# Graph attention on one core: odd chunks' mask bytes moved by DMA copies in place of VectorE shifts, masks two pairs ahead, no T on ScalarE

## Chip, cores and metric

One Trainium2 chip, one NeuronCore. The metric is the time on the device in microseconds of one execution of the whole program (four graph layers). The time of a kernel is the median of its runs.

## What is computed

Three graph attention layers and one neighbour-sum layer on 4096 nodes with 512 features; after each, the residual is added and a layer norm taken. One mask (`adj`, 4096 x 4096, symmetric, about 1.6% ones) serves all. The attention of layer 0, cut to what matters:

```python
Wh   = jnp.einsum('ni,hio->hno', x, W)          # 8 heads of 64 (layers 0, 1), 4 of 128 (layer 2)
f1   = jnp.einsum('hno,ho->hn', Wh, a1)
f2   = jnp.einsum('hno,ho->hn', Wh, a2)
e    = jax.nn.leaky_relu(f1[:, :, None] + f2[:, None, :], 0.2)
e    = jnp.where(adj[None] > 0, e, NEG)
h    = jnp.einsum('hnm,hmo->hno', jax.nn.softmax(e, axis=-1), Wh)
```

Layer 1 adds an elu, layer 2 adds self loops and an elu, layer 3 is a matrix product plus a rank-one neighbour term.

## The kernel before

Since a leaky relu has two slopes, exp(leaky(f1_i + f2_j)) is a product of a factor of i and a factor of j, with one pair of factors where f1_i + f2_j is positive and another where it is negative. So attention needs, for each edge, only the sign of f1_i + f2_j. The kernel builds two 0-or-factor matrices per chunk of 128 source nodes j: S holds the factor of j where there is an edge and the sign is positive, T where there is an edge and the sign is negative. TensorE (PE) multiplies both with the value rows and accumulates in PSUM; the factors of i are applied when the sums are read.

**Tiles and loops.** Every layer has 16 blocks (`m`): a head `h` and a range of target nodes `i`, 2048 wide in layers 0 and 1 (two ranges, eight heads) and 1024 wide in layer 2 (four ranges, four heads). A block runs over all 32 chunks of j in four rounds (`jq`) of eight chunks (`u`), which are four pairs (`k`). PE makes for each S and each T of a chunk one group of 32 matmuls in layers 0 and 1 (16 column pieces, two value parts of 65 columns) and of 16 in layer 2 (8 pieces, two parts of 129 columns): 64 groups a block.

**A pair's way through the engines.** A pair shares one 16-bit word per (j, i): the even chunk's sign in the high byte, the odd chunk's in the low byte.
- ScalarE, `signs` (L1161 to 1166): two Sign activations, one for each byte, write `y[k]` (four buffers) from the f1 row that is broadcast to all partitions (`f1b`).
- VectorE, `masked` (L1201 to 1206): one AND of `y[k]`, as 32-bit words, with the packed adjacency bytes (`mask`).
- VectorE, `high_part` (L1219): from `y[k]` the S and the T of the even chunk (`matrices`, L1208 to 1217): S by "at least 256", T by "below 0". The low byte does not matter to either test.
- VectorE, `shift` (L1223 to 1228): `w` = `y[k]` shifted 8 bits left, so that the odd chunk's byte stands in the high byte. There are two `w` buffers.
- VectorE, `low_part` (L1230): S and T of the odd chunk from `w`. Of the eighth chunk (u = 7) VectorE makes S alone; ScalarE makes T (`t_part`, L1168 to 1173), a Relu of the shifted byte scaled by the negated factor (`ndelta`, which the preparing stages make at L431 and L894).

S and T have two buffers each (even and odd chunk), so that VectorE can be two chunks ahead of PE.

**Orders written by hand.** VectorE, `pair` (L1234 to 1241): high part, shift, mask of the next pair, low part. Around the end of a block (L1280 to 1295) the next block's first high part, shift and mask come first, then `read_sums` (L1243, two multiplies that read PSUM and wait for PE's last group), then `add_parts`, `invert` and `normalise` between the next pairs. ScalarE (L1175 to 1197) makes signs two pairs ahead (`AHEAD = 2`) and puts `t_part` of a round behind the first two signs of the next. SP, which issues all DMAs of this stage (L1125 to 1155), goes head by head: the last quarter of the next head's values (`next_values`), the next f1 row (`f1_load`), the store of the last block's result (`store`), then the three other quarters of the values as PE gets done with them.

**PE** (L1302 to 1329) begins each block with eight small zeroing matmuls (L1326) after the sums of the block before were read (`acc_read`), then waits for each S and T in turn; its semaphores `s_ready` and `t_ready` are one for each buffer.

Of the kernel before, what the change touches and what calls it, by code (L numbers as in the profile page):

```python
# [14 lines left out]
I32 = mybir.dt.int32  # L15
# [125 lines left out]
def load_and_prepare(nc, lay, number, x_in, w, a_src, a_dst, v_dram, f1_dram, cols, ident, adj, mask, ident_bf):  # L141
# [12 lines left out]
    f12, beta, ndelta, rowf = cols  # L154
# [8 lines left out]
    with ctx:  # L163
# [144 lines left out]
        def _(dve):  # L308
# [121 lines left out]
            dve.wait_ge(beta_ready, ONE + 1)  # L430
            nc.vector.tensor_scalar(ndelta[:, :, 0:H], beta[:, :, 1, 0:H], -1.0, None, ALU.mult).then_inc(rf_step, 1)  # L431
# [167 lines left out]
def prepare(nc, lay, number, x_in, attn, elu, w, a_src, a_dst, x_out, v_dram, f1_dram, cols, ident):  # L599
# [7 lines left out]
    f12, beta, ndelta, rowf = cols  # L607
# [5 lines left out]
    with ctx:  # L613
# [146 lines left out]
        def _(dve):  # L760
# [132 lines left out]
            dve.wait_ge(beta_ready, ONE + 1)  # L893
            nc.vector.tensor_scalar(ndelta[:, :, 0:H], beta[:, :, 1, 0:H], -1.0, None, ALU.mult).then_inc(rf_step, 1)  # L894
# [156 lines left out]
def attend(nc, lay, number, mask, v_dram, f1_dram, attn, cols, ident_bf):  # L1051


    H, D, VW, IB, NIB, CB, CPB = lay.H, lay.D, lay.VW, lay.IB, lay.NIB, lay.CB, lay.CPB
    f12, beta, ndelta, rowf = cols
# [8 lines left out]
    with ctx:  # L1064
# [12 lines left out]
        w = [sb(f"w{b}", [P, IB], I16) for b in range(2)]  # L1077
# [8 lines left out]
        low_byte = [t[:, :].bitcast(I8).rearrange("p (i k) -> p k i", k=2)[:, 1, :] for t in w]  # L1086
# [13 lines left out]
        start_at_one(nc, sems)  # L1100
# [6 lines left out]
        def _(sp):  # L1107
# [16 lines left out]

            def head(h, first, last):  # L1125
                for ib in range(NIB):
                    m = h * NIB + ib
                    if not (first and ib == 0):
                        if ib == 0:
                            next_values(h - 1, m - 1, ROUNDS - 1)  # L1130
                        if not (last and ib == NIB - 1):
                            for k in range(PAIRS):
                                sp.wait_ge(y_ready[k], ONE + 2 * ROUNDS * m)
                            if ib == NIB - 1:
                                f1_load(h + 1, 0, 0)
                            else:
                                f1_load(h, ib + 1, (ib + 1) % 2)
                        if ib == 0:
                            store(h - 1, NIB - 1, m - 1)
                        else:  # L1140
                            store(h, ib - 1, m - 1)
                    if ib == NIB - 1 and not last:
                        for q in range(ROUNDS - 1):
                            next_values(h, m, q)
# [647 lines left out]
```

## Time and profile before

| | us |
|---|---|
| median of the runs before | 4569.95 (4567.8 to 4571.62, 3 runs) |
| the profiled execution, whole | 4567.74 |
| its span, first to last instruction | 4565.9 |
| PE busy in the span | 3933.8 (86%) |
| VectorE (DVE) busy | 3914.8 (86%) |
| ScalarE (ACT) busy | 3201.8 (70%) |
| attention of layer 0, from its first zeroing matmul to that of the 16th block | 297.2 to 1403.8 |
| the same of layer 1 | 1717.4 to 2825.2 |
| the same of layer 2 | 3177.4 to 4152.0 |

The engines in the rows: PE is TensorE's matmuls, PEld its weight loads, DVE is VectorE, ACT is ScalarE, SPq is the SyncE queue that issues DMAs. A row of the timeline begins with the start and the length in us, merges equal neighbours (x32 is 32 of them) and has in brackets the idle time of the engine before it and what ended it. Neighbouring instructions of one engine overlap at their ends (a length of 0.75 us can have its follower 0.66 us later), and so do PE's groups, so that the pace is read from starts. Two rows of one timeline with "..." between them are not neighbours.

### The profile page before, as it was taken

The page shows a single profiled execution, that of the slowest core. Times are in us where ns is not written, and L with a number is a line of the kernel's source. Part 1 is how long each engine was busy: PE and PEld are TensorE (multiplying, and loading weights), DVE is VectorE, ACT ScalarE, POOL GpSimd, SP SyncE. Part 2 cuts the span into 40 slices and gives each one's busy share as a digit, 9 for nine tenths or more (in the row PEclk, how much of TensorE's full clock was granted, in tenths as well). Part 3 has the DMA queues.
Part 4 walks back from the last instruction along what each step waited for, and adds up shares of the span by engine and source line. Part 5 has one row for each costly group of instructions (what it writes and reads, how often), then busy time and mean ns, then how long its engine had stood idle before and what let it go on. Part 6 is the DMA issues. An engine that isn't in the chain of part 4 may idle for free. (4 is left out here: it accounts for less than half of the span.)

```text
span 4565.9 us, 200816 instructions
## 1 busy us (share of the span) xinstructions
PE 3933.8 (86%) x85794; PEld 3517.1 (77%) x85794; DVE 3914.8 (86%) x6165; ACT 3201.8 (70%) x2276; POOL 238.2 (5%) x104
## 2 busy tenths in 40 slices
PE   6979999999998679999999999586999999998680
PEld 3459989898998338999989998433999999998350
DVE  7889999999999879999999999795777777776657
ACT  4569989999997339999999999443655556554421
POOL 1310000000000240000000000042000000000000
PEclk9989999999999899999999999797999999999775
DMA  8941011101110641111111100353010010100625
GB/s 323 375 167 46 24 37 32 46 28 37 37 37 9 224 173 44 37 37 42 28 37 32 46 28 23 110 203 122 14 40 29 21 49 18 51 18 9 221 95 218
DMA packets 264766, 361.52 MB, mean 79 GB/s; under 512 B 79713, under 2 KB 178017, under 8 KB 252417
## 3 DMA queue, kind: packets, MB, share of 16 engines
q1 hardware_dynamic: 260480, 352.42, 22.6%
q10 hardware_dynamic: 4224, 8.39, 0.5%
q8 instruction: 26, 0.43, 0.0%
q14 instruction: 36, 0.29, 0.0%
HBM read 242.35 MB, written 118.42 MB: 79 GB/s over the span
## 5 line engine op out<-in xcount | busy, mean ns | idle before, releaser
L1165 ACT ACTIVATE y<-f1b,f 128x2048 int8<-128x2048 f32 (+1 forms) x1536 | 2492.3, 1707 | 99.3 <-DVE w L1227 67.5
L1316 PE MATMUL acc<-val,S 128*128 x40960 | 1841.9, 202 | 52.5 <-issue 15.0
L1316 PE MATMUL acc<-val,T 128*128 x40960 | 1786.8, 200 | 1.3 <-ACT T L1172 1.3
L1316 PEld LDWEIGHTS acc<-val,S 128*128 128x128 bf16 x40960 | 1656.3, 99 | 103.2 <-issue 88.8
L1316 PEld LDWEIGHTS acc<-val,T 128*128 128x128 bf16 x40960 | 1627.3, 99 | 1.8 <-issue 1.6
L1205 DVE TENSOR_TENSOR y<-y,mask 128x1024 int32<-128x1024 int32 (+1 forms) x768 | 798.2, 1039 | 37.0 <-ACT y L1165 36.9
L1172 ACT ACTIVATE T<-w,ndelta 128x2048 bf16<-128x2048 int8 (+1 forms) x192 | 328.4, 1711 | 544.3 <-PE acc L1316 367.8
L1212 DVE TENSOR_SCALAR S<-y,beta 128x2048 bf16<-128x2048 int16 (+1 forms) x768 | 506.7, 660 | 172.2 <-PE acc L1316 172.0
L1216 DVE TENSOR_SCALAR T<-y,beta 128x2048 bf16<-128x2048 int16 (+1 forms) x768 | 507.4, 661 | 134.7 <-PE acc L1316 134.3
L1212 DVE TENSOR_SCALAR S<-w,beta 128x2048 bf16<-128x2048 int16 (+1 forms) x768 | 504.8, 657 | 0.6 <-PE acc L1316 0.6
L1227 DVE TENSOR_SCALAR w<-y 128x1024 int32<-128x1024 int32 (+1 forms) x768 | 455.9, 594 | 0.0
L1216 DVE TENSOR_SCALAR T<-w,beta 128x2048 bf16<-128x2048 int16 (+1 forms) x576 | 379.7, 659 | 7.4 <-PE acc L1316 0.5
L979 POOL TENSOR_TENSOR vh<-vf,vh 128x1040 f16<-128x1040 f32 (+1 forms) x64 | 159.1, 2502 | 2712.7 <-ACT vh L938 2712.6
L1019 PE MATMUL pW<-w_sb,xT 128*128 128x512 f32 x512 | 232.1, 608 | 0.0
L1019 PEld LDWEIGHTS pW<-w_sb,xT 128*128 128x128 f32 x512 | 97.9, 196 | 123.5 <-issue 123.5
L1326 PE MATMUL acc<-ident_bf 128*128 128x2 bf16 x384 | 17.1, 165 | 199.8 <-DVE part L1249 138.4
L1326 PEld LDWEIGHTS acc<-ident_bf 128*128 128x128 bf16 x384 | 13.1, 99 | 206.3 <-issue 144.6
L938 ACT ACTIVATE vh<-vf 128x1040 f16<-128x1040 f32 (+1 forms) x64 | 69.2, 1082 | 118.9 <-DVE vf L833 115.8
L996 PE MATMUL pT<-ident,x 128*128 128x128 f32 x256 | 44.3, 329 | 112.5 <-DVE x L117 84.2
L1249 DVE TENSOR_TENSOR part<-acc,rowf 128x1040 f32<-128x1040 f32 (+1 forms) x96 | 114.1, 1229 | 21.5 <-PE acc L1316 21.5
L439 ACT ACTIVATE mask<-adj_words 128x1024 int16<-128x1024 bf16 x64 | 65.4, 1024 | 90.7 <-PE adj_words L559 90.1
L996 PEld LDWEIGHTS pT<-ident,x 128*128 128x128 f32 x256 | 34.7, 168 | 117.6 <-issue 116.2
(189 smaller groups left out, 2105.9 us busy)
## 6 DMA issues: line engine op xcount, KB each, us to landing
adj_raw<-in_adj SPq DMA_DIRECT2D x64, 1024.0 KB, 7.8
values<-vh SPq DMA_DIRECT2D x64, 520.0 KB, 3.0
val<-values SPq DMA_DIRECT2D x64, 520.0 KB, 3.9
f1b<-f_rows SPq DMA_DIRECT2D x32, 1024.0 KB, 5.2
attended<-part SPq DMA_DIRECT2D x48, 512.0 KB, 3.3
values<-vh SPq DMA_DIRECT2D x32, 516.0 KB, 2.7
val<-values SPq DMA_DIRECT2D x16, 1032.0 KB, 5.4
x<-in_x SPq DMA_DIRECT2D x16, 1024.0 KB, 8.9
```

The lines of the kernel that those rows point to most:

```text
L938: nc.scalar.activation(vh[s][:, :, :, 0, :], vf[s][:, :, :, :], ACT.Copy).then_inc(high_ready[s], 1)
L979: nc.gpsimd.tensor_tensor(vh[s][:, :, :, 1, :], vf[s][:, :, :, :], vh[s][:, :, :, 0, :], ALU.subtract)\
L996: last = nc.tensor.transpose(pT[c % 2][:, kc, :], x[:, b, c, kc * P:(kc + 1) * P], ident[:, :])
L1019: last = nc.tensor.matmul(pW[c][:, :], xT[:, b, c, kc, :], w_sb[:, kc, :], start=kc == 0, stop=kc == KC - 1)
L1165: nc.scalar.activation(sign_byte[k][:, 1 - byte, :], f1b[s][:, 0, :], ACT.Sign, bias=f12[:, U * jq + 2 * k + byte, bass.ds(H + h, 1)]).the ...
L1172: nc.scalar.activation(T[1][:, :], low_byte[(PAIRS - 1) % 2], ACT.Relu, scale=ndelta[:, U * jq + u, bass.ds(h, 1)])\
L1205: nc.vector.tensor_tensor(z, z, mask32[:, PAIRS * jq + k, bass.ds(ib * (IB // 2), IB // 2)], ALU.bitwise_and)\
L1212: nc.vector.tensor_scalar(S[b][:, :], words, 256.0, beta[:, U * jq + u, 0, bass.ds(h, 1)], ALU.is_ge, ALU.mult).then_inc(s_ready[b], 1)
L1216: nc.vector.tensor_scalar(T[b][:, :], words, 0.0, beta[:, U * jq + u, 1, bass.ds(h, 1)], ALU.is_lt, ALU.mult).then_inc(t_ready[b], 1)
L1227: nc.vector.tensor_scalar(w[k % 2][:, :].bitcast(I32), y[k][:, :].bitcast(I32), 8, -16711936, ALU.logical_shift_left, ALU.bitwise_and).the ...
L1249: nc.vector.tensor_tensor(part[:, k, :, :, :], acc[:, :, 0:CPB * 2 * D1].rearrange("p n (q k d) -> p k n q d", q=CPB, k=2)[:, k], rowf[:, ...
L1316: last = nc.tensor.matmul(acc[:, c // CPB, at:at + D1], M[u % 2][:, c * P:(c + 1) * P], val[:, U * jq + u, v0:v0 + D1], start=False, stop= ...
```

## The change

- `shift` goes. In its place SP copies `y[k]` to `w[k]` inside SBUF by a DMA, each partition's 2 x IB bytes to an address one byte higher (`move`), so that the odd chunk's byte lands in the high byte of the same word; the byte below it is the neighbour's, which the tests don't see. `w` has four buffers now, each one word longer, and the first word of each is cleared once.
- A copy waits for the mask of its pair (`z_ready`) and for the low T of the round before, the last reader of that `w` (`t_ready[2k + 1]`).
- SP's list is rewritten around the copies: each load and store stands behind a certain copy.
- VectorE masks two pairs ahead: `pair` is now mask of pair k + 2, high part, low part. The low part waits for the copy (`w_moved`).
- VectorE makes all eight T of a round. `t_part` and `ndelta` go.
- ScalarE makes signs three pairs ahead (`AHEAD = 3`); a pair's signs wait for the high T of the round before (`t_ready[2k]`) and for the copy that read `y[k]` (`w_moved`).
- `s_ready` and `t_ready` are one for each of the eight chunks of a round; `z_ready` starts at zero.

The diff, without the lines that only drop `ndelta`:

```diff
@@ attend: buffers and semaphores
-        w = [sb(f"w{b}", [P, IB], I16) for b in range(2)]
+        w = sb("w", [P, PAIRS, IB + 2], I16)
...
-        low_byte = [t[:, :].bitcast(I8).rearrange("p (i k) -> p k i", k=2)[:, 1, :] for t in w]
+        moved_from = [t[:, :].bitcast(I8) for t in y]
+        moved_to = [w[:, k, :].bitcast(I8)[:, 1:2 * IB + 1] for k in range(PAIRS)]
...
-        w_ready = [sem(f"w_ready{k}") for k in range(PAIRS)]
-        s_ready = [sem(f"s_ready{b}") for b in range(2)]
-        t_ready = [sem(f"t_ready{b}") for b in range(2)]
+        w_cleared = sem("w_cleared")
+        w_moved = [sem(f"w_moved{k}") for k in range(PAIRS)]
+        s_ready = [sem(f"s_ready{u}") for u in range(U)]
+        t_ready = [sem(f"t_ready{u}") for u in range(U)]
...
-        start_at_one(nc, sems)
+        start_at_one(nc, [s for s in sems if s not in z_ready])
@@ SP
+            def move(m, jq, k):
+                R = m * ROUNDS + jq
+                sp.wait_ge(z_ready[k], ONE + R)
+                sp.wait_ge(t_ready[2 * k + 1], ONE + R)
+                sp.dma_start(moved_to[k], moved_from[k]).then_inc(w_moved[k], 16)
...
+                    entry = ib == 0 and not first
+                    for jq in range(ROUNDS):
+                        for k in range(PAIRS):
+                            move(m, jq, k)
+                            if k == 0:
+                                if jq == 0 and entry:
+                                    next_values(h - 1, m - 1, ROUNDS - 2)
+                                if jq == 1 and ib > 0:
+                                    store(h, ib - 1, m - 1)
+                                if jq == 1 and entry:
+                                    store(h - 1, NIB - 1, m - 1)
+                                if jq >= 2 and ib == NIB - 1 and not last:
+                                    next_values(h, m, jq - 2)
+                            if jq == 0 and k == 1 and not (first and ib == 0) and not (last and ib == NIB - 1):
+                                for i in range(PAIRS):
+                                    sp.wait_ge(y_ready[i], ONE + 2 * ROUNDS * m)
+                                if ib == NIB - 1:
+                                    f1_load(h + 1, 0, 0)
+                                else:
+                                    f1_load(h, ib + 1, (ib + 1) % 2)
+                            if jq == 0 and k == PAIRS - 1 and entry:
+                                next_values(h - 1, m - 1, ROUNDS - 1)
@@ ScalarE
-            AHEAD = 2
+            AHEAD = 3
...
-                act.wait_ge(w_ready[k], ONE + R)
+                act.wait_ge(t_ready[2 * k], ONE + R)
+                act.wait_ge(w_moved[k], ONE + 16 * R)
...
-            def t_part(m, jq):
...
                 with act.Fori(1, ROUNDS) as jq:
-                    for k in range(AHEAD):
-                        signs(m, s, jq, k)
-                    t_part(m, jq - 1)
-                    for k in range(AHEAD, PAIRS):
+                    for k in range(PAIRS):
                         signs(m, s, jq, k)
@@ VectorE
-                if u < U - 1:
-                    dve.wait_ge(t_used[b], ONE + n)
-                    nc.vector.tensor_scalar(T[b][:, :], words, 0.0, beta[:, U * jq + u, 1, bass.ds(h, 1)],
-                                            ALU.is_lt, ALU.mult).then_inc(t_ready[b], 1)
+                dve.wait_ge(t_used[b], ONE + n)
+                nc.vector.tensor_scalar(T[b][:, :], words, 0.0, beta[:, U * jq + u, 1, bass.ds(h, 1)],
+                                        ALU.is_lt, ALU.mult).then_inc(t_ready[u], 1)
...
-            def shift(m, jq, k):
...
             def low_part(m, jq, k):
-                dve.wait_ge(w_ready[k], ONE + m * ROUNDS + jq + 1)
-                matrices(m, jq, 2 * k + 1, w[k % 2][:, :])
+                dve.wait_ge(w_moved[k], ONE + 16 * (m * ROUNDS + jq) + 16)
+                matrices(m, jq, 2 * k + 1, w[:, k, 0:IB])
+
+            def mask_ahead(m, jq, k, follows):
+
+                if k < PAIRS - 2:
+                    masked(m, jq, k + 2)
+                elif follows is not None:
+                    masked(*follows, k + 2 - PAIRS)
 
             def pair(m, jq, k, follows):
+                mask_ahead(m, jq, k, follows)
                 high_part(m, jq, k)
-                shift(m, jq, k)
-                if k < PAIRS - 1:
-                    masked(m, jq, k + 1)
-                elif follows is not None:
-                    masked(*follows, 0)
                 low_part(m, jq, k)
...
+            nc.vector.memset(w[:, :, 0:1], 0).then_inc(w_cleared, 1)
             masked(0, 0, 0)
+            masked(0, 0, 1)
...
                 rest_of(m, (m + 1, 0))
+                mask_ahead(m + 1, 0, 0, None)
                 high_part(m + 1, 0, 0)
-                shift(m + 1, 0, 0)
-                masked(m + 1, 0, 1)
                 read_sums(m)
                 low_part(m + 1, 0, 0)
                 add_parts(m)
+                mask_ahead(m + 1, 0, 1, None)
                 high_part(m + 1, 0, 1)
                 invert(m)
-                shift(m + 1, 0, 1)
-                masked(m + 1, 0, 2)
+                low_part(m + 1, 0, 1)
                 normalise(m)
-                low_part(m + 1, 0, 1)
-                pair(m + 1, 0, 2, None)
+                pair(m + 1, 0, 2, (m + 1, 1))
                 pair(m + 1, 0, 3, (m + 1, 1))
@@ PE
-                        pe.wait_ge(ready[u % 2], ONE + n + 1)
+                        pe.wait_ge(ready[u], ONE + R + 1)
```

## Rows read from the trace of the kernel before

**Rows 1.** Busy time by stretch: us, PE, PEld, DVE, ACT, POOL, PEclk, DMA share, GB/s.
```profile
297.20:1403.80 1106.60, 1036.54 (x30840) 1011.70 (x30840) 1088.68 (x1457) 1030.94 (x545) 0.00 (x0) 0.97 0.12 35
1717.40:2825.20 1107.80, 1037.72 (x30840) 1012.60 (x30840) 1089.15 (x1457) 1031.18 (x545) 0.00 (x0) 0.97 0.12 35
3177.40:4152.00 974.60, 925.79 (x15482) 921.30 (x15482) 705.58 (x1451) 570.38 (x542) 0.00 (x0) 0.97 0.09 29
```

**Rows 2.** Groups by line and form: xcount, busy us, mean ns, idle before it.
```profile
L1165 ACT ACTIVATE y<-f1b,f 128x2048 int8<-128x2048 f32 x1024 | 1951.9, 1992 | 17.0 <-DMA f1b<-f_rows 17.0
...
L1205 DVE TENSOR_TENSOR y<-y,mask 128x1024 int32<-128x1024 int32 x512 | 623.0, 1217 | 26.8 <-ACT y L1165 26.8
...
L1227 DVE TENSOR_SCALAR w<-y 128x1024 int32<-128x1024 int32 x512 | 349.1, 682 | 0.0
```

**Rows 3.** Timeline of ScalarE, layer 0, one round.
```profile
609.45 2.00 ACT L1172 ACTIVATE T<-w,ndelta 128x2048 bf16<-128x2048 int8 x1 [5.78 <-DVE w L1227]
611.36 15.25 ACT L1165 ACTIVATE y<-f1b,f 128x2048 int8<-128x2048 f32 x8
626.51 1.99 ACT L1172 ACTIVATE T<-w,ndelta 128x2048 bf16<-128x2048 int8 x1
```

**Rows 4.** Timeline, layer 0: four VectorE instructions in a row.
```profile
620.30 0.75 DVE L1216 TENSOR_SCALAR T<-y,beta 128x2048 bf16<-128x2048 int16 x1
...
620.96 0.69 DVE L1227 TENSOR_SCALAR w<-y 128x1024 int32<-128x1024 int32 x1
621.56 1.22 DVE L1205 TENSOR_TENSOR y<-y,mask 128x1024 int32<-128x1024 int32 x1
...
622.70 0.75 DVE L1212 TENSOR_SCALAR S<-w,beta 128x2048 bf16<-128x2048 int16 x1
```

**Rows 5.** Timeline of PE, layer 0: inside a block, and over its end.
```profile
649.42 1.17 PE L1316 MATMUL acc<-val,S 128*128 x32
...
656.44 1.15 PE L1316 MATMUL acc<-val,T 128*128 x32
...
662.92 1.17 PE L1316 MATMUL acc<-val,T 128*128 x32
...
667.79 2.06 PE L1316 MATMUL acc<-val,S 128*128 x32 [0.23 <-issue]
669.66 1.91 PE L1316 MATMUL acc<-val,T 128*128 x32
671.41 1.17 PE L1316 MATMUL acc<-val,S 128*128 x32
```

**Rows 6.** Timeline of PE, layer 2: nine groups.
```profile
3425.56 1.09 PE L1316 MATMUL acc<-val,S 128*128 x16
...
3433.93 1.09 PE L1316 MATMUL acc<-val,T 128*128 x16
```

**Rows 7.** Timelines of the starts of layer 0 and of layer 2.
```profile
291.52 20.94 ACT L1165 ACTIVATE y<-f1b,f 128x2048 int8<-128x2048 f32 x11 [8.29 <-DMA f1b<-f_rows]
...
296.71 0.76 DVE L1212 TENSOR_SCALAR S<-y,beta 128x2048 bf16<-128x2048 int16 x1
...
297.75 2.02 PE L1316 MATMUL acc<-val,S 128*128 x32 [0.22 <-DVE S L1212]
...
3168.05 10.50 ACT L1165 ACTIVATE y<-f1b,f 128x1024 int8<-128x1024 f32 x10 [14.75 <-DMA f1b<-f_rows]
...
3177.44 0.37 PE L1326 MATMUL acc<-ident_bf 128*128 128x2 bf16 x8 [26.58 <-DMA val<-values]
```

**Rows 8.** A stretch of the adjacency load (columns as rows 1), then DMA issues.
```profile
100.00:200.00 100.00, 88.49 (x432) 49.11 (x431) 89.40 (x144) 52.31 (x66) 33.27 (x15) 0.93 0.98 372
...
f1b<-f_rows SPq DMA_DIRECT2D x32, 1024.0 KB, 5.2
attended<-part SPq DMA_DIRECT2D x48, 512.0 KB, 3.3
...
f1b<-f_rows SPq DMA_DIRECT2D x16, 512.0 KB, 3.8
```

More of the change, by code:

```diff
@@ L153, in load_and_prepare @@
     H, D = lay.H, lay.D
-    f12, beta, ndelta, rowf = cols
+    f12, beta, rowf = cols
     G = 4
@@ L606, in prepare @@
     H, D = lay.H, lay.D
-    f12, beta, ndelta, rowf = cols
+    f12, beta, rowf = cols
     G = 4
@@ L1054, in attend @@
     H, D, VW, IB, NIB, CB, CPB = lay.H, lay.D, lay.VW, lay.IB, lay.NIB, lay.CB, lay.CPB
-    f12, beta, ndelta, rowf = cols
+    f12, beta, rowf = cols
     D1 = D + 1
@@ L1127, in head @@
                     m = h * NIB + ib
[L1128 to L1144, printed above, removed]
+                    entry = ib == 0 and not first
[20 more added lines that the diff above has]
+                                next_values(h - 1, m - 1, ROUNDS - 1)
             f1_load(0, 0, 0)
@@ L1149, in _ @@
             f1_load(0, 1, 1)
+            sp.wait_ge(w_cleared, ONE + 1)
             head(0, True, False)
@@ L1187, in rounds @@
                         signs(m + 1, 1 - s, 0, k)
-                t_part(m, ROUNDS - 1)
             act.wait_ge(f1_loaded[0], ONE + 16)
@@ L1212, in matrices @@
                 nc.vector.tensor_scalar(S[b][:, :], words, 256.0, beta[:, U * jq + u, 0, bass.ds(h, 1)],
[L1213 to L1217 removed]
+                                        ALU.is_ge, ALU.mult).then_inc(s_ready[u], 1)
+                dve.wait_ge(t_used[b], ONE + n)
+                nc.vector.tensor_scalar(T[b][:, :], words, 0.0, beta[:, U * jq + u, 1, bass.ds(h, 1)],
+                                        ALU.is_lt, ALU.mult).then_inc(t_ready[u], 1)
             def high_part(m, jq, k):
[L1220 removed]
+                dve.wait_ge(z_ready[k], ONE + m * ROUNDS + jq)
                 matrices(m, jq, 2 * k, y[k][:, :])
[L1223 to L1232 removed]
+            def low_part(m, jq, k):
+                dve.wait_ge(w_moved[k], ONE + 16 * (m * ROUNDS + jq) + 16)
[5 more added lines that the diff above has]
+                    masked(*follows, k + 2 - PAIRS)
             def pair(m, jq, k, follows):
+                mask_ahead(m, jq, k, follows)
                 high_part(m, jq, k)
[L1236 to L1240 removed]
                 low_part(m, jq, k)
@@ L1727, in gat_kernel @@
         rowf = sb("rowf", [P, NC, 16], F32)
-        ndelta = sb("ndelta", [P, NC, 8], F32)
         loops = sb("loops", [P, 2 * P], I16)
@@ L1731, in gat_kernel @@
         ident_bf = sb("ident_bf", [P, P], BF16)
-        cols = (f12, beta, ndelta, rowf)
+        cols = (f12, beta, rowf)
         made = ctx.enter_context(nc.semaphore("ident_made"))
```

17 lines of the change are left out of this document (removed).

## Prediction

> **What bounds the kernel now.** I read first the busy times of the three attention stretches, 15 blocks each [rows 1]. Layers 0 and 1 take 1106.60 and 1107.80 us, 73.77 and 73.85 us a block, and in both VectorE is busy for over 98% of it; layer 2 takes 974.60 us, 64.97 a block, with VectorE at 72%, ScalarE at 59% and PE at 95%. So the first two are near a limit of VectorE, the third is PE's. Then the costs by shape [rows 2]: in layers 0 and 1 a sign pass takes 1.99 us, a mask 1.22, a shift 0.68.
>
> The timelines of one round (eight chunks, four pairs) say who paces it. ScalarE goes from one T to the next in 17.06 us (609.45 to 626.51) without a hole: eight signs of 1.906 (15.25 in all) and a T of 1.99 [rows 3]. VectorE's steps, start to start, are 0.66 for an S or T, 0.60 for a shift, 1.14 for a mask [rows 4]; 15 of the first, 4 of each other: 9.90 + 2.40 + 4.56 = 16.86. Two engines share the pace. PE could go faster: seven groups of 32 matmuls lie 7.02 us apart where it has work, 1.003 a group [rows 5], 16.05 for a round's 16 groups. It waits the remaining 1.0 us.
>
> Between blocks PE stands: the group begun at 662.92 would be followed at 663.92, 664.92, 665.92; its followers begin at 667.79, 669.66 and 671.41 [rows 5]. That is 5.49 us lost, of which 3.87 is PE waiting for the reading of the sums, and 1.6 two groups of 1.87 and 1.75 us after that stand, near twice 1.003 (by their length the lower level, 1.2 GHz). Layer 2 shows what a block costs when PE sets the pace: nine groups in 8.37 us, 0.930 each [rows 6], 64 of them 59.52, and 64.97 - 59.52 = 5.45 around them. The same boundary.
>
> **The change, part by part.**
>
> *Shifts go, one T comes to VectorE.* VectorE per round: 4 masks of 1.14 and 16 S or T of 0.66, 15.12 us. *ScalarE makes no T:* 8 x 1.906 = 15.25. Both fall under PE's 16.05, so PE paces layers 0 and 1. A block is then 64 x 1.003 + 5.49 = 69.68 us, 4.09 and 4.17 less than now. Over 16 blocks each: 65.4 + 66.7 = 132.1 us off. Layer 2 is PE's before and after: 0.
>
> Does the boundary stay? VectorE still reads the sums (unchanged instructions) only after PE's last group, with S and T of the next block's first chunk already made. Work that it does after the read (add, invert, normalise) lies under PE's first groups. Bound: 5.49 is measured for a VectorE that is nearly late, 5.45 for one that waits; I keep 5.49.
>
> *The copies.* Four a round on SP's queue, 512 KB each (256 KB in layer 2), SBUF to SBUF, which no row of before shows. Two prices count. Throughput: the adjacency load moves 372 GB/s at 0.98 share [rows 8], so 0.524 MB take 1.41 us of all engines; a pair's time is 4.01, and the attention's other traffic has a share of 0.12 [rows 1]. Latency: the nearest row by shape is layer 2's f1 load, 128 rows of 4 KB, 512 KB, 3.8 us from issue to landing; a 512 KB store takes 3.3, a load of double the size 5.2 [rows 8]. I take 3.8. The time there is: the mask of pair k+2 stands at the head of pair k, so the copy has the rest of pair k (4.01 - 1.14 = 2.87), pair k+1 (4.01), and mask, S and T of pair k+2 (2.46), 9.3 us, before the low half's S asks for it. It is hidden, cost 0. A copy that starts one byte off a word has no row at all; that is the rival below.
>
> The Trainium skill ("DMA: Bandwidth & Descriptors", How a descriptor splits into AXI transactions) says a transaction has to start on a 256-byte boundary, so that a descriptor beginning elsewhere pays one more. Estimated by that page, a 4096-byte row takes 17 in place of 16 and the copy 1.50 us in place of 1.41: the sum would stay, and the rival of slow copies would have no place. No row here shows it, and that rival's chance below is set without it.
>
> *New waits and what queues behind them.* On SP a copy waits for its mask and for the last reader of its w buffer, one round back and long done. Behind it stand the value loads, f1 loads and stores, which are moved past copies: each value load's and store's own wait is by then met (the load after a block's first copy asks for a PE round that ended earlier, the store for a normalise that VectorE did one mask before). They start up to a pair later and have a block to land. On VectorE the low half waits for the copy; all later masks, hence ScalarE and SP, stand behind it. On ScalarE each pair of signs waits for the high T of the round before and for the copy, with all later signs behind it. From that T's end to the mask that needs the new signs there are 1.55 us of pair k and 4.01 of pair k+1, 5.56; two signs need 3.9. Spare: 1.6.
>
> *Three masks before the first S.* The first S of a layer now waits for three pairs of signs instead of one. In layer 0 ScalarE starts at 291.52, eleven signs take 20.94 (1.90 each), the S starts at 296.71 and PE at 297.75 [rows 7]; four more signs are +7.6 us on the path, and layer 1 begins alike: +15.2. The bound below is 0, if PE's start had been held by the value load anyway; it begins its S group with VectorE's S, so I take the whole. In layer 2 PE waits until 3177.44 for values, while ScalarE starts at 3168.05 with signs of 1.05 [rows 7]: six signs, a mask and an S (under 2 us) end by 3176.4. Cost 0 there.
>
> *Small edits together.* The negated factors (three small multiplies), a memset and nine more semaphores per layer: nearest rows are instructions of 0.7 to 1.2 us on far more data [rows 2], so between -3 and +2 us in all. I take 0.
>
> **Sum.** Profiled execution 4567.7 (span 4565.9) - 132.1 + 15.2 = 4450.8. The median of the runs, 4569.95, lies 2.2 above that execution: 4453.
>
> **Rivals.**
>
> *1. The engines hold one another.* Signs, masks, copies and S/T form a ring, with VectorE at 94% and ScalarE at 95% of PE's pace. If each wait that arrives late costs a few tenths, a round lands between 16.05 and 17.06: at the middle +0.5 us over 128 rounds, 4517; at its far end the gain is gone and only the later start is left, 4585. For it: the spare is 1.6 us in the sign loop. Against it: in layer 2 VectorE waits on PE all the time and PE keeps 0.930 a group without holes [rows 6].
>
> *2. The odd byte makes the copies slow (ends slower).* Place: the DMA engines, one copy per pair. It binds once a copy takes more than 4.01 us of the engines, 2.8 times the aligned 1.41, and loses against now from 73.8 / 16 = 4.61 us, 3.3 times. At four times (5.64) a block of layers 0 and 1 takes 90.2 us, 16.4 more, 32 blocks: +525; layer 2's half-size copies (2.82 of a pair's 3.72) stay hidden. With the later start 5108. For: no row of this trace shows a copy inside SBUF or an odd start. Against: rows of 4 KB and more run near the full rate elsewhere.
>
> *3. It does only half:* if PE's pace at full load fell (a clock granted lower), the gain shrinks. Layer 2 holds PE at 95% busy and a granted 0.97, the same as layers 0 and 1 now [rows 1], so this has next to no chance; its price, one hundredth of clock, would be 23 us.
>
> **Chances and range.** Forecast 0.75, rival 1 0.13 (nearly all of it still faster), rival 2 0.09, rival 3 and the rest 0.03. The forecast's own range: the later start hidden (-15), small edits (-3), against half a microsecond per block at the boundary (+16) and small edits (+2): 4435 to 4471. To hold 8 in 10 it reaches into rival 1, up to 4495. Rival 2 is left out. A measurement of this kernel tells about 0.2% (9 us) from no change: faster 0.88, within it 0.02, slower 0.10.
>
> **What would show it.** Right: the zeroing matmuls of layers 0 and 1 begin every 69.7 us; PE's groups lie 1.003 apart inside a block; VectorE's idle there is ended by PE; no ScalarE T; copies land in about 4 us and the DMA share of those stretches rises from 0.12 to some 0.47 (1.41 of 4.01 more); PE's first group 7.6 us later after ScalarE's first sign. Wrong: VectorE's low S idle behind the copy (rival 2, the landing then above 9 us or the DMA share near 1), VectorE's mask idle behind ScalarE or holes of PE in every round (rival 1), block periods of layer 2 off 64.97.

## The result and the profile after

The changed kernel takes 4525.3 us (median of 4 runs, 4523.98 to 4527.32), the kernel before beside it 4570.64 (4567.8 to 4571.62): ratio 0.9903, 95% interval 0.9891 to 0.9915. It is 45 us faster. The sign of the forecast was right; its size, 117 us, was not, and the time lies outside the range (4435 to 4495).

Read first the same three stretches as [rows 1], fifteen blocks each, from the zeroing matmuls of a layer's first block to those of its last: us, then PE, PEld, DVE, ACT and POOL busy, PEclk, DMA share, GB/s.

```profile
298.90:1381.80 1082.90, 1020.33 (x30842) 1008.28 (x30843) 1009.09 (x1277) 943.84 (x488) 0.00 (x0) 0.95 0.42 153
1697.80:2781.20 1083.40, 1020.60 (x30841) 1008.46 (x30842) 1010.23 (x1277) 944.18 (x488) 0.00 (x0) 0.95 0.42 153
3133.10:4110.50 977.40, 927.00 (x15482) 922.39 (x15483) 658.00 (x1273) 528.22 (x482) 0.00 (x0) 0.97 0.27 94
```

Against [rows 1] layer 0 is 23.7 us shorter, layer 1 24.4 shorter and layer 2 2.8 longer: -45.3, where the two profiled executions differ by -43.8. (Forecast: 15 x 4.09 less the later start of 7.6 = -53.8, then 15 x 4.17 less 7.6 = -54.9, then 0, plus one more block in each.) Now the groups that answer to [rows 2], from the page: xcount | busy us, mean ns | idle before, releaser.

```profile
L1178 ACT ACTIVATE y<-f1b,f 128x2048 int8<-128x2048 f32 (+1 forms) x1536 | 2546.1, 1713 | 799.7 <-DVE T L1217 739.3
L1207 DVE TENSOR_TENSOR y<-y,mask 128x1024 int32<-128x1024 int32 (+1 forms) x768 | 800.1, 1042 | 61.0 <-ACT y L1178 36.6
L1214 DVE TENSOR_SCALAR S<-w,beta 128x2048 bf16<-128x2048 int16 (+1 forms) x768 | 508.7, 662 | 174.2 <-PE acc L1312 162.0
```

The wait has turned round as forecast. VectorE's S of the low half stands behind PE, ScalarE's signs behind VectorE's T (739 us in all, where signs waited 99 us in the whole program before), and the masks hardly wait for ScalarE. PE sets the pace of all three layers, so what is missing has to be found on PE. The copies and the DMA queue that carries them, from the page (KB of one, median us from issue to landing; then packets, MB, share of the 16 engines' span):

```profile
q1 hardware_dynamic: 371072, 688.01, 41.9%
...
w<-y SPq DMA_DIRECT2D x512, 512.0 KB, 2.9
...
w<-y SPq DMA_DIRECT2D x256, 256.0 KB, 2.3
```

A copy lands in 2.9 us where 3.8 were taken and 9.3 were there. A block lasts about 71.7 us, a sixteenth of it 4.48, and the DMA share rose by 0.30, so a copy costs the engines 0.30 x 4.48 = 1.34 us (forecast 1.41). The share is 0.42 and not the forecast's 0.47, mostly because that set 1.41 against a pair of 4.01 us, which leaves the boundary out. Here is PE, layer 0, over one round's start, a block's end, and the next block's first pairs.

```profile
644.22 1.17 PE L1312 MATMUL acc<-val,T 128*128 x32
645.52 1.28 PE L1312 MATMUL acc<-val,S 128*128 x32
646.63 1.15 PE L1312 MATMUL acc<-val,T 128*128 x32
...
660.67 1.18 PE L1312 MATMUL acc<-val,T 128*128 x32
664.86 0.37 PE L1322 MATMUL acc<-ident_bf 128*128 128x2 bf16 x8 [3.02 <-DVE part L1246]
665.49 2.02 PE L1312 MATMUL acc<-val,S 128*128 x32 [0.25 <-issue]
667.31 1.95 PE L1312 MATMUL acc<-val,T 128*128 x32
669.07 1.82 PE L1312 MATMUL acc<-val,S 128*128 x32
670.73 1.17 PE L1312 MATMUL acc<-val,T 128*128 x32
...
674.74 1.17 PE L1312 MATMUL acc<-val,T 128*128 x32
675.89 1.30 PE L1312 MATMUL acc<-val,S 128*128 x32
677.03 1.15 PE L1312 MATMUL acc<-val,T 128*128 x32
```

And VectorE's steps that matter for it:

```profile
643.34 0.74 DVE L1214 TENSOR_SCALAR S<-y,beta 128x2048 bf16<-128x2048 int16 x1
...
672.72 1.22 DVE L1263 TENSOR_TENSOR part<-part,rden 128x1024 f32<-128x1024 f32 x1
...
674.99 0.75 DVE L1214 TENSOR_SCALAR S<-y,beta 128x2048 bf16<-128x2048 int16 x1
```

Read distances of starts against the forecast's 1.003 a group. Three places are longer.

- *A round's start.* 644.22 to 645.52 is 1.30, the next 1.11: 0.40 lost. The S it needs was made from 643.34 to 644.08, over 1.4 us earlier: PE isn't starved. Three such starts lie inside a block: 1.2 us. The fourth is at the block's head, in the 0.63 us between the zeroing and the first group, and counts with the boundary.
- *After the stand.* Three slow groups, 1.82, 1.76 and 1.66, not the 1.87 and 1.75 read from [rows 5]. From 660.67 to 665.49 are 4.82, so the boundary costs 4.82 - 1.00 + (5.24 - 3.01) = 6.05, not 5.49: +0.56.
- *The first round's third pair.* 674.74 to 675.89 is 1.15, the next 1.14: PE waits for an S that began at 674.99, behind normalise and mask: +0.26 to 0.29.

Together 2.0 to 2.1 us a block. Taking each layer's first block out of the stretch (79.0 us in layer 0, by the zeroing matmuls), the other fourteen of layer 0 average (1082.90 - 79.0) / 14 = 71.7 against the forecast 69.68: 2.0. Over 32 blocks that is 65 of the 72 us missing. The granted clock in the first of the slow groups and after the last (columns as above):

```profile
665.49:667.31 1.82, 1.82 (x32) 1.80 (x33) 1.82 (x3) 0.00 (x0) 0.00 (x0) 0.50 0.00 0
...
670.73:674.74 4.01, 4.01 (x135) 4.01 (x132) 3.44 (x4) 3.54 (x2) 0.00 (x0) 1.00 0.00 0
```

0.50 is the lower of the two levels, 1.2 GHz, granted after the 3 us in which PE stood; then the full 2.4 GHz comes back. Layer 2 has a loss of its own at its start, in the timelines of SP, VectorE and PE there:

```profile
3119.89 7.13 SPq L1113 DMA_DIRECT2D val<-values  x4
...
3130.08 9.90 SPq L1129 DMA_DIRECT2D w<-y  x4
...
3138.01 0.49 DVE L1214 TENSOR_SCALAR S<-w,beta 128x1024 bf16<-128x1024 int16 x1 [6.22 <-DMA w<-y]
...
3138.65 1.94 PE L1312 MATMUL acc<-val,S 128*128 x16 [1.35 <-DVE S L1214]
```

The first copy goes out at 3130.08 behind four value loads and an f1 load (their issue ends only at 3129.96) and lands 7.9 us later, not 2.3; VectorE stands 6.22 us for it, and then PE.

### The profile page after: what moved, and what is told of

Read it like the earlier page. It is cut to its first block and busy times, and to the rows that moved or that the text cites. A ratio compares the mean times of both kernels' runs of the same rounds, so it can differ in the third digit from the quotient of the medians.

```text
span 4522.2 us, 201719 instructions
## 1 busy us (share of the span) xinstructions
PE 3903.5 (86%) x85794; PEld 3513.9 (78%) x85794; DVE 3684.6 (81%) x5589; ACT 2955.0 (65%) x2084; POOL 234.6 (5%) x104
## 3 DMA queue, kind: packets, MB, share of 16 engines
q1 hardware_dynamic: 371072, 688.01, 41.9%
## 5 line engine op out<-in xcount | busy, mean ns | idle before, releaser
L1178 ACT ACTIVATE y<-f1b,f 128x2048 int8<-128x2048 f32 (+1 forms) x1536 | 2546.1, 1713 | 799.7 <-DVE T L1217 739.3
L1217 DVE TENSOR_SCALAR T<-w,beta 128x2048 bf16<-128x2048 int16 (+1 forms) x768 | 509.5, 663 | 124.3 <-PE acc L1312 93.6
L1015 PE MATMUL pW<-w_sb,xT 128*128 128x512 f32 x512 | 234.2, 612 | 0.0
L1322 PE MATMUL acc<-ident_bf 128*128 128x2 bf16 x384 | 17.5, 166 | 199.2 <-DVE part L1246 135.5
L547 PE MATMUL pW<-w_sb,xT 128*128 128x512 f32 x256 | 119.3, 609 | 0.0
L1553 PE MATMUL pW_3a<-wT_3a,w_rows_3a 128*128 128x512 f32 x256 | 111.2, 593 | 0.0
```

Source lines behind the costliest of these rows:

```text
L547: last = nc.tensor.matmul(pW[c % 2][:, :], xT[:, g % 2, c, kc, :], w_sb[:, kc, :], start=kc == 0, stop=kc == KC - 1)
L1015: last = nc.tensor.matmul(pW[c][:, :], xT[:, b, c, kc, :], w_sb[:, kc, :], start=kc == 0, stop=kc == KC - 1)
L1178: nc.scalar.activation(sign_byte[k][:, 1 - byte, :], f1b[s][:, 0, :], ACT.Sign, bias=f12[:, U * jq + 2 * k + byte, bass.ds(H + h, 1)]).the ...
L1217: nc.vector.tensor_scalar(T[b][:, :], words, 0.0, beta[:, U * jq + u, 1, bass.ds(h, 1)], ALU.is_lt, ALU.mult).then_inc(t_ready[u], 1)
L1553: last = nc.tensor.matmul(pW[c][:, :], xT[:, b, c, kc, :], wT[:, kc, :], start=kc == 0, stop=kc == KC - 1)
```

## Experiments

Twelve kernels ran, each beside the kernel before, whose medians were 4568.8 to 4569.8 us. Unless it says otherwise an edit is made to the changed kernel; a gain or loss "of its own" is against 4525.3.

**1. Is the loop's turn the hole at a round's start?** Two rounds, then all four, in one pass of PE's loop.

```
-                with pe.Fori(0, ROUNDS) as jq:
-                    sums(m, jq)
+                with pe.Fori(0, ROUNDS // 2) as j2:
+                    for odd in range(2):
+                        sums(m, 2 * j2 + odd)
```
```
-                with pe.Fori(0, ROUNDS) as jq:
+                for jq in range(ROUNDS):
```

> The changed kernel with TensorE's loop over the four rounds written as two passes of two rounds; nothing else differs. Loop theory: the 0.41 us that PE loses at each round's start is its own queue (the jump back, with the register work for the waits and addresses behind it), not a late S. One of the three holes inside a block is then left if the jump is what costs: blocks of layers 0 and 1 at 70.9 us in place of 71.7, 4525 - 32 x 0.82 = 4499. If it is the register work of each round, which stays, some 4520. Ring theory (VectorE, ScalarE and the copies hold one another at 16.46 a round): no change, 4525, the holes stay at every round.

> The changed kernel with TensorE's four rounds of a block written out, so that no jump and no register address stands between rounds. Loop theory: all three holes go, 3 x 0.41 = 1.24 us a block, blocks of layers 0 and 1 at 70.4 to 70.5, 4525 - 40 = 4485; layer 2 keeps 64.9, since its longer matmuls hide the queue's work. Ring theory: PE then waits for S in another place, block 71.7, 4525. A third possibility, a longer program that PE has to fetch: new stands of PE ended by nothing the profile shows, slower than 4525.

Measured: two rounds 4909.71 (ratio 1.0748, 1.073 to 1.0766), four rounds 4571.94 (1.0006, 0.9997 to 1.0016). Both lose against the changed kernel, and not by the loop or the ring theory: it is the third possibility named for four rounds. The queue that carries instructions moved 26 packets and 0.43 MB in the changed kernel; with two rounds, and PE's waits beside it:

```profile
q8 instruction: 657, 10.76, 0.9%
...
PE acc L1312 <- issue: 283.6, 206, 4.8
PE acc L1322 <- issue: 100.2, 23, 5.4
```

So the longer loop body is fetched again and again, and PE stands with nothing that released it ("issue"): 283.6 us in front of the groups, 100.2 in front of the zeroing. It is a matter of length: of the 657 packets 299 fall into each of the fifteen-block stretches of layers 0 and 1, 20 a block, where a pass of two rounds holds 1024 matmuls and as many weight loads, and 5 into that of layer 2, where it holds half as many and the blocks stay at 65.0. With four rounds (731 packets, 11.98 MB) the reading still answers the question, in PE's timeline at a round's start (654.57) and at the block's end:

```profile
653.56 1.17 PE L1312 MATMUL acc<-val,T 128*128 128x65 f16 x32
654.57 1.18 PE L1312 MATMUL acc<-val,S 128*128 128x65 f16 x32
...
669.62 1.18 PE L1312 MATMUL acc<-val,T 128*128 128x65 f16 x32
674.81 0.37 PE L1322 MATMUL acc<-ident_bf 128*128 128x2 bf16 x8 [4.02 <-issue]
```

The 30 groups from 640.50 to 669.62 all lie 0.99 to 1.02 apart, over a round's start: without the loop's turn the hole is gone. In layer 0 the gain is spent at the block's end, 5.19 us from the last group to the zeroing (4.19 above), and in holes of the next block's first round, up to 1.8 us, both ended by "issue".

**2. How much of the hole is PE's wait for a value load?** At each round's head PE computes a number from the loop's registers and waits for the last quarter of the head's values (L1304), a load done long before. VectorE, whose first S every PE round waits for anyway, waits in its place.

```
-                pe.wait_ge(v_last_loaded, ...)
...
                 dve.wait_ge(s_used[b], ONE + n)
+                if u == 0:
+                    dve.wait_ge(v_last_loaded, ...)
```

> The changed kernel with TensorE's wait for the last quarter of the values, one at each round's start, moved to VectorE (before the round's first S, which TensorE waits for in any case). The loop stays as short as it was. Loop theory: of the 0.41 us at a round's start the jump takes some 0.1, this wait 0.1, the register work of the S wait and of the addresses 0.2; one tenth goes, the interval at a round's start falls from 1.30 to 1.20, blocks of layers 0 and 1 from 71.69 to 71.3, 4525 - 13 = 4512. If the hole is the jump's alone: 4525.

Measured: 4482.63 (4478.17 to 4485.7), ratio 0.9805 (0.9789 to 0.9821): 42.7 of its own. PE at a round's start and after a stand:

```profile
639.55 1.17 PE L1313 MATMUL acc<-val,T 128*128 x32
640.72 1.28 PE L1313 MATMUL acc<-val,S 128*128 x32
641.83 1.15 PE L1313 MATMUL acc<-val,T 128*128 x32
...
731.45 0.37 PE L1323 MATMUL acc<-ident_bf 128*128 128x2 bf16 x8 [3.02 <-DVE part L1248]
731.89 2.02 PE L1313 MATMUL acc<-val,S 128*128 x32
733.72 1.58 PE L1313 MATMUL acc<-val,T 128*128 x32
735.14 1.16 PE L1313 MATMUL acc<-val,S 128*128 x32
```

The intervals are 1.17 and 1.11 here; over all round starts of layers 0 and 1 their medians are 1.12 and 1.11, so 0.18 of the 0.40 was the wait and its arithmetic and the rest the loop's turn: 0.54 a block, 17 us over 32 blocks. (Written out in four rounds, run 1, the same wait still stands in front of each round and no hole shows, so it costs this only behind a loop's turn.) The fourth wait, at the block's head, goes too: from the zeroing to the first group are 0.44 us (731.45 to 731.89) for 0.63, 0.19 a block, 6 us over 32 blocks; layer 2 gains the same there (4.53 from its last group to the first of the next block, 4.72 in the changed kernel), 3 us over 16.

Another part came unasked: after this stand PE ran 1.83, 1.42, then 1.00, a loss of 1.24 instead of 2.23. The stand after it lost 1.58, the one before it 2.59. Over fourteen stands of each layer the mean is 1.90 in layer 0 and 1.85 in layer 1, for 2.23 in both: 0.36 less, 12 us over 32 blocks. Why the full clock comes back after a varying number of groups these runs don't settle; that it did is in the starts. With 1 us more that layer 2 saves in the same way (973.7 us for its fifteen blocks, 977.4 before the edit), these parts make 39, and the two profiled executions differ by 38.3; the other 4 of the 42.7 are the spread between the runs.

**3. Was the hole a cost already in the kernel before?** The same edit there.

> The kernel before, with only the one edit that VectorE waits for the value load of a round's last chunk in place of PE's queue. Theory (in the kernel before, VectorE and ScalarE set the pace, 17.06 us a round against PE's 16.05, so what PE's queue loses at the head of a round lies inside PE's spare microsecond): 4570, within 9 of the kernel before, block periods 73.8. Rival (the hole was already a cost before, since PE runs straight behind the sums' S at each round's start): up to 0.54 us a block and what the clock gives back, 17 to 43 us faster, 4527 to 4553.

Measured: 4553.63 (4550.11 to 4557.25), ratio 0.9961 (0.9946 to 0.9976), 16 us faster: the time at the edge of the rival, but hardly by the rival's way. The hole itself was there, in the timeline of PE of the kernel before, in the two groups ahead of the first that [rows 5] shows:

```profile
646.02 1.17 PE L1316 MATMUL acc<-val,T 128*128 x32
647.31 1.27 PE L1316 MATMUL acc<-val,S 128*128 x32
648.42 1.15 PE L1316 MATMUL acc<-val,T 128*128 x32
```

Here the block's fourth round begins: 1.29 and 1.11, the same hole, while VectorE had made that S from 644.68 to 645.42. The other wait of that round, 660.53 to 661.82, stands before the last chunk's S and is VectorE's lateness. So the "remaining 1.0 us" of PE was not all waiting: its own round was 16.45, and 0.6 was to spare. That 0.6 covers the hole. The edit takes 0.19 off each of a block's three inner round starts, but from its fifth group to its last a block of layer 0 takes 62.96 us for 63.07 (means of fifteen blocks): 0.11 of the 0.58 is kept, and the rest goes into later waits for VectorE. Inside a block the theory holds. The three stretches, columns as above:

```profile
297.80:1399.80 1102.00, 1040.83 (x30841) 1012.49 (x30841) 1087.40 (x1457) 1031.00 (x545) 0.00 (x0) 0.97 0.12 35
1714.70:2817.60 1102.90, 1041.55 (x30840) 1013.42 (x30840) 1087.44 (x1457) 1030.90 (x545) 0.00 (x0) 0.97 0.12 35
3172.70:4142.10 969.40, 923.02 (x15480) 918.60 (x15480) 705.43 (x1451) 570.36 (x542) 0.00 (x0) 0.98 0.10 30
```

Against [rows 1] they are 4.6, 4.9 and 5.2 us shorter, so a third of the gain is layer 2's, where PE set the pace already. About half of it comes at the block's head: 0.17 us less from the zeroing to the first group, in layer 2 0.16, 8 us over the 48 blocks. The slow groups behind the stand lose about 0.1 less in all three layers.

**4. The first S.** One pair ahead, not two, in a layer's first block.

```
-            masked(0, 0, 0)
-            masked(0, 0, 1)
-            for k in range(PAIRS):
-                pair(0, 0, k, (0, 1))
+            masked(0, 0, 0)
+            for R in range(ROUNDS * PAIRS):
+                high_part(0, R // PAIRS, R % PAIRS)
+                q = R + 1
+                masked(q // (ROUNDS * PAIRS), q // PAIRS % ROUNDS, q % PAIRS)
+                low_part(0, R // PAIRS, R % PAIRS)
```

> The changed kernel with the first block of each layer masked one pair ahead (S of pair 0 right after the first mask) and the second mask of the lead taken at the end of that block, while PE waits for the sums. Start theory: the first S comes 7.6 us earlier in layers 0 and 1, first blocks at 71.7 to 73 in place of 79.0 and 80.0, 4525 - 14 = 4511. Rival: with a lead of one pair the copy (2.9 us to land, 0.3 to issue) stands in the way in every pair of that block, so that the first block loses as much as it gained: 4525.

Measured: 4514.86 (4510.43 to 4517.29), ratio 0.9882 (0.9866 to 0.9899), 10 us of its own. PE's first S group comes at 299.01 (306.77 in the changed kernel), but the S group of the first pair's odd chunk only at 306.23, since VectorE stood for that pair's copy, which went out at 298.14 behind the f1 load of 294.75 and landed some 7 us later:

```profile
305.32 0.75 DVE L1214 TENSOR_SCALAR S<-w,beta 128x2048 bf16<-128x2048 int16 x1 [3.46 <-DMA w<-y]
```

It is the only copy that VectorE waits for in that block, so the rival holds for the first pair alone. A layer's start gives back 2.5 and 5.1 us of its 7.3 to 8.3, and layer 2's first block 1.8.

**5. The copies.** None at all (each w filled with a constant); then their target one byte lower, an even start.

```
-                            move(m, jq, k)
```
```
-        moved_to = [w[:, k, :].bitcast(I8)[:, 1:2 * IB + 1] for k in range(PAIRS)]
+        moved_to = [w[:, k, :].bitcast(I8)[:, 0:2 * IB] for k in range(PAIRS)]
```

> The changed kernel without the copies and without the waits for them; w is filled once and the odd chunks' S and T are made from that constant, so the moving of the odd chunks' bytes is left out. Theory (the copies are hidden): blocks of layers 0 and 1 stay at 71.7; only the first block of layer 2, where the first copy landed behind the value loads, gets back its 1.9 us, 4523. Rival (copies cost by traffic, on the array's clock, SBUF or the queue of value loads): blocks below 71.7, for each tenth of a microsecond a block 3 us less; 4510 or lower would show it.

> The changed kernel with each copy's destination one byte lower, at the start of the row, so that the move by a byte is left out and the odd chunks are made from the even chunk's byte. If an odd start costs, the copies land sooner than 2.9 us here and the DMA share of the attention of layers 0 and 1 falls below 0.42 (by the page's one transaction in 17, to 0.40); the time stays 4525 in either case, since the copies have more than 9 us. Rival: the copies are what holds the blocks at 71.7: below 4515.

Measured: without copies 4517.92 (4516.34 to 4523.34), ratio 0.9891 (0.9874 to 0.9907). The blocks of layers 0 and 1 stay at 71.7; half of the 7 us are in the layers' first blocks, most of it in layer 2's (65.3 for 67.8), and another 2.5 in two blocks of layer 0 (69.9 and 71.0) behind stands after which the slow groups lost 0.1 and 1.5 us for 2.2. At an even byte, one run, 4521.8, with these rows of its page:

```profile
q1 hardware_dynamic: 371072, 688.01, 41.9%
...
w<-y SPq DMA_DIRECT2D x512, 512.0 KB, 2.9
```

Both rows are those of the changed kernel to the digit. An odd start costs nothing that can be seen against an even one. The rule of the Trainium skill ("DMA: Bandwidth & Descriptors", How a descriptor splits into AXI transactions) that the prediction weighed is about 256-byte boundaries, and no run here shows whether it holds: the four rows of `w` lie 4100 bytes apart (2052 in layer 2), so that of the four pairs' copies at most one can begin on such a boundary at the even byte. By the Trainium skill's count of transactions in that section the seventeenth would be an estimated 1.1 points of the 41.9% if all copies were affected (512 x 1.34 us and, in layer 2, 0.18 of some 1040 us make 19 of the 41.9), and so under 0.3 here.

**6. The shift back on VectorE,** directly behind the high half's S and T, all else as changed.

```
-                            move(m, jq, k)
...
                 high_part(m, jq, k)
+                shift(m, jq, k)
                 low_part(m, jq, k)
```

> The changed kernel with VectorE's shifts in place of the copies (four buffers of w, all eight T on VectorE, the order of the masks as in the changed kernel). Theory (each engine has to come below TensorE's pace): VectorE needs 16 x 0.66 + 4 x 0.60 + 4 x 1.14 = 17.5 us a round and sets the pace, blocks of 74.8 to 75.6, 4525 + 112 = 4637. Rival (the gain is ScalarE's relief from T and the early masks; the shifts were hidden): 4525.

Measured: 4771.4, one run. VectorE's steps in layer 0:

```profile
643.42 0.69 DVE L1224 TENSOR_SCALAR w<-y 128x1024 int32<-128x1024 int32 x1
644.35 0.75 DVE L1213 TENSOR_SCALAR S<-w,beta 128x2048 bf16<-128x2048 int16 x1 [0.24 <-DVE w L1224]
...
648.14 0.69 DVE L1224 TENSOR_SCALAR w<-y 128x1024 int32<-128x1024 int32 x1
```

The shift costs 0.93, not 0.60, since its reader stands right behind it and waits for its end, and a pair takes 648.14 - 643.42 = 4.72 us. Four of those make 18.9 a round, and the blocks rise to some 79.8. The kernel before had a mask between the two. With something between them here as well, VectorE's steps would add up to the 17.5 a round of the theory, an estimate and not a run; that too is above the 17.06 of the kernel before.

**7. ScalarE's T back,** from the moved bytes, behind two pairs of the next round's signs; then behind three.

```
                 with act.Fori(1, ROUNDS) as jq:
-                    for k in range(PAIRS):
+                    for k in range(2):
                         signs(m, s, jq, k)
+                    t_part(m, jq - 1)
+                    for k in range(2, PAIRS):
+                        signs(m, s, jq, k)
```

> The changed kernel with the T of a round's last chunk back on ScalarE (as in the kernel before, read from the moved bytes), the copies and the masks two pairs ahead kept. Theory (ScalarE's pass is what the old pace hung on beside the shifts: eight signs of 1.91 and a T of 1.99 make 17.2 us a round): blocks of layers 0 and 1 at 73 to 74.5 us, 4575 to 4610 us, and VectorE's masks idle behind ScalarE. Rival (the shifts alone held the kernel before, and ScalarE's ninth pass hides behind PE's 16.45 a round and its stand at the boundary): blocks 71.7 to 72.5, 4525 to 4550 us.

Measured: 5315.0, one run, far outside both. One row of ScalarE says why:

```profile
644.62 2.00 ACT L1190 ACTIVATE T<-w,ndelta 128x2048 bf16<-128x2048 int8 x1 [6.08 <-PE acc L1332]
```

T stood 6.08 us for PE to be done with the T buffer, and behind it stood the third pair's signs, for which the masks, now two pairs ahead, were waiting. My placing made a ring, so the run says nothing about the size of T. Hence the second kernel.

> The kernel of act_t with ScalarE's T one place later in its order: behind three pairs of the next round's signs in place of two. In act_t the T stood 4.7 to 6.1 us for PE's use of the T before it, with the third pair's signs behind it that VectorE's masks, two pairs ahead, were waiting for. Theory (at this place the wait for PE hides, and ScalarE's pass of eight signs and a T, 17.2 us, sets the pace): blocks of layers 0 and 1 at 73 to 74.5 us, 4575 to 4610 us. Rival (the shifts alone held the kernel before; the ninth pass hides in the stand at the boundary and behind 16.45 a round): blocks 71.7 to 72.5, 4525 to 4550 us. Third case (the T still waits for PE with signs behind it that VectorE needs): above 4640, ScalarE idle in front of the T, ended by PE.

Measured: 4549.85 (4548.7 to 4555.71), ratio 0.9964 (0.9948 to 0.998): 24.6 slower of its own, at the rival's end. ScalarE in layer 0:

```profile
643.18 1.99 ACT L1190 ACTIVATE T<-w,ndelta 128x2048 bf16<-128x2048 int8 x1
...
660.22 1.99 ACT L1190 ACTIVATE T<-w,ndelta 128x2048 bf16<-128x2048 int8 x1
...
671.67 3.90 ACT L1183 ACTIVATE y<-f1b,f 128x2048 int8<-128x2048 f32 x2 [1.89 <-DVE T L1234]
```

From T to T it is 17.04, the pace of [rows 3], without a hole; but around the block's boundary ScalarE waits again, so it catches up there and only part of its excess over PE's 16.45 is paid. Inside the rounds the T costs PE 1.3 us a block, 42 over 32 blocks; the slow groups behind the stands happen to lose 0.5 a block less here (1.69 and 1.78 for 2.23), which gives 16 back. Both halves of the change count: with T alone given back more than half the gain is lost, with the shift alone given back, at the place tried, all of it and more.

**8. The normalise,** one pair later in a block's first round.

```
-                normalise(m)
                 pair(m + 1, 0, 2, (m + 1, 1))
+                normalise(m)
```

> The changed kernel with the normalise of the block before put behind the third pair of the new block in place of before it. Theory: in each block's first round PE waits 0.15 us for the third pair's S and loses 0.11 more in restarting, since VectorE has the normalise and a mask between two pairs there; both go, 0.26 x 32 = 8 us, 4517, intervals 8 and 9 of that round at 1.0. Rival: the hole only moves to the fourth pair: 4525.

Measured: 4523.06 (4522.67 to 4523.36), ratio 0.9897 (0.988 to 0.9913). The rival holds: the third pair is on time and the fourth waits in its place (medians of 1.16 and 1.11 in front of its first two groups, where the third pair's now lie 1.00 apart). The 2 us are no more than the runs scatter.

**9. The three edits that don't hurt, together:** 2, 4 and 8.

> The changed kernel with three edits at once: VectorE, not PE, waits for the value load of a round's last chunk; the normalise stands behind the third pair of a block's first round; the first block of a layer masks one pair ahead. Theory (each edit takes away a cost of another place, so the gains add): 4482.6 of the first alone, less 10 for the start (4525.3 - 4514.9), less 2 for the normalise (4525.3 - 4523.1): about 4471, blocks of layers 0 and 1 at 70 to 70.6 us, first blocks 2 to 3 us shorter than the changed kernel's, 65 to 66 in layer 2. Rival (with the hole at a round's start shorter, VectorE's order in the boundary block is what PE waits for, and the normalise moved behind the third pair now starves the fourth): blocks no shorter than the 70.6 of the first edit alone, the time at 4472 to 4483.

Measured: 4471.45 (4469.35 to 4475.78), ratio 0.9785 (0.9772 to 0.9798). The gains add, and this kernel is faster than the kernel before and the changed one. Its three stretches take 1061.1, 1062.4 and 971.5 us, where the changed kernel's take 1082.9, 1083.4 and 977.4. By run 8 the late normalise has next to no share in that.

## Why the prediction was right in direction and wrong in size

- *Who paces.* Right. VectorE and ScalarE fell under PE, their waits turned round, and PE's groups lie about 1.003 apart inside a round. Run 7 shows ScalarE's T to be worth 25 us; run 6 shows that a shift right in front of its reader, with all T on VectorE, costs more than the whole gain. A shift at another place was not run.
- *The failed step: "16.05 for a round's 16 groups", and with it "64 x 1.003".* A round takes 16.45. Seven intervals that begin behind a round's start and end before the next were taken for all 64, though PE's program turns its loop and waits at each round's head. Run 1 (hole gone in straight-line code) and run 2 (0.18 of it is the wait) show what the 0.40 is; run 3 shows that before the change 0.6 us a round of spare time covered it inside a block, so that it was the change itself that put it on the path. Cost: 1.2 us a block, 39 us of the 72 missing.
- *"Does the boundary stay? ... I keep 5.49"*: mis-sized. It is 6.05, one more group at the lower clock: 0.56 a block, 18 us. The 5.49 was taken at one boundary, but at an ordinary one: over fourteen boundaries each, the kernel before averages 5.60 in layer 0 and 5.68 in layer 1. What failed is the carrying over. Behind a stand the groups of the kernel before lost 1.28 to 1.62 us at eleven of these fourteen boundaries of layer 0 and 2.40 to 2.62 at three; in the changed kernel they lose 2.20 to 2.36 at all fourteen. Why there are two or three slow groups after stands of the same 3 us is open; run 2 shows that their number moves with an edit that leaves the stand at 3.02 us.
- *"Work that it does after the read ... lies under PE's first groups."* Not quite: normalise and mask make the third pair's S late by 0.26 to 0.29 a block, 8 to 9 us. Run 8 only moved the loss to the fourth pair.
- *The copies.* Right: hidden (run 5: blocks unchanged without them), 2.9 us to land, 1.34 us of the engines. The rival of the odd byte is out: it needed a copy above 4.01 us of the engines.
- *Three masks before the first S.* Right in layers 0 and 1: from ScalarE's first sign to PE's first S group 13.5 us (293.24 to 306.77), before 6.23 [rows 7], so +7.3 where 7.6 was forecast; run 4 gave 10 us back, and not 15, since the first pair's copy then stood in the way. *"Cost 0 there"* for layer 2 is wrong by 2.9: three masks, an S and a T were ready, but the first low half needed a copy that went out behind the value loads; I had checked VectorE's path and not the copy's place on SP's queue there.
- *Rival 1* (the engines hold one another) named nearly the right time, 4517, by a wrong mechanism: VectorE and ScalarE wait for PE, not PE for them, save at the third pair. Its sign, holes of PE in every round, came true all the same, and so could not tell the ring from PE's own loop.
- *Rival 3* (a lower clock at full load) did not happen: inside the rounds the groups still lie 1.003 apart. The granted clock of the stretches of layers 0 and 1 fell from 0.97 to 0.95, in the slow groups behind the stands.

The sum with the measured terms: 4450.8 + 32 x 2.02 + 0.4 (starts) + 2.9 = 4518.7 against a profiled 4524. The last 5 us lie outside the attention blocks, most of them between layers 0 and 1 (248.5 us from the last group's start to the next zeroing, 244.8 before), and stay open.

## What to carry to other kernels

When an edit hands the pace to another engine, read that engine's cost over whole turns of its loops, from a stretch where it is busy through: the loop's turn, the waits at its head and the seams between blocks are part of its pace, and a hole that "starvation" seems to explain may be its own, covered so long as another engine is slower and paid for once it is not. If the data it waits for were ready a microsecond earlier, they are not what it waits for. A wait that is always met can still cost queue time at a loop's head, so there it belongs to the engine with slack; and before unrolling, look at the instruction queue's packets for a body that is fetched again. A loss behind a stand should be averaged over many boundaries, and can still change with the kernel, as here.

## Unexpected on the hardware

- PE's loop body of one round (512 matmuls and as many weight loads in layers 0 and 1) runs without a fetch per pass; a body of two rounds is fetched again and again (26 to 657 packets on the instruction queue), at 384 us for this kernel; the whole block as one body costs 47. In layer 2 that body of four rounds, 1024 matmuls, is fetched too (149 packets in fifteen blocks), and PE shows no stand for it.
- A wait long met, on a value computed from registers, cost PE 0.18 us at each turn of the loop in layers 0 and 1, and nothing that shows in straight-line code. In layer 2, whose matmuls come at 0.93 for sixteen, it shows at the block's head alone, with 0.19.
- A copy inside SBUF of 512 KB lands in 2.9 us and of 256 KB in 2.3, at an odd byte as at an even one.
- The edit that took 0.18 us a round off PE also changed how many groups run at the lower clock after stands of the same 3.02 us: 12 us of its 38.
